# The first three normalisations of the last stage moved into the inverse transform's second half

**Profile.** One profiled execution on the slowest core, in us unless ns is written; L12 is line 12 of the kernel. 1 busy time (PEld: TensorE's weight loads), 2 busy tenths in 40 slices (PEclk: granted clock), 3 DMA queues, 4 the chain that ended last, 5 costly groups with the idle time before them and its releaser, 6 DMA issues.

```text
span 26634.2 us, 417659 instructions
## 1 busy us (share of the span) xinstructions
PE 22485.3 (84%) x126340; PEld 17192.7 (65%) x126340; DVE 18672.2 (70%) x22541; ACT 16109.8 (60%) x31745; POOL 15424.3 (58%) x7633
## 2 busy tenths in 40 slices
PE   7888888888888888888888888888888888888888
PEld 6566665666656666566665666656666566666666
DVE  7667676676766767667676676766767667676676
ACT  6565665656656566565665656656566565665655
POOL 5565565655656555565555555555555556555565
PEclk9999999999999999999999999999999999999999
DMA  1111111111111111111111111111111111101111
GB/s 21 37 26 37 24 25 37 26 37 24 25 37 26 37 24 25 37 26 37 24 25 37 26 37 24 25 37 26 37 24 25 36 26 37 29 22 36 26 37 31
DMA packets 952915, 796.01 MB, mean 30 GB/s; under 512 B 70450, under 2 KB 861138, under 8 KB 951604
## 3 DMA queue, kind: packets, MB, share of 16 engines
q1 hardware_dynamic: 951668, 780.04, 13.2%
HBM read 138.57 MB, written 134.22 MB: 10 GB/s over the span
## 4 chain that ended last, share of the span: by engine, by line
PE 39%; DVE 23%; ACT 15%; issue 10%; DMA 5%; SPq 4%; DVEq 2%; POOL 2%; ACTq 0%; POOLq 0%
DVE arena L953 5%; DVE parts L947 5%; DMA arena<-arena 4%; PE ps L369 3%; PE ps L337 3%; SPq L1320 3%; PE ps L1117 3%; PE ps L384 2%; DVE ps L500 2%; PE ps L420 2%; PE ps L621 2%; PE ps L1030 2%; PE ps L1032 2%; PE ps L1164 2%; ACT arena L427 2%
## 5 line engine op out<-in xcount | busy, mean ns | idle before, releaser
L993 POOL TENSOR_TENSOR arena<-arena 128x1152 f32<-128x1152 f32 x2080 | 5635.1, 2743 | 554.4 <-ACT arena L981 527.2
L1293 POOL TENSOR_TENSOR parts<-arena,vectors 64x520 fp32r<-64x520 f32 x2048 | 2917.6, 1425 | 4117.5 <-ACT parts L1178 4038.2
L581 POOL TENSOR_TENSOR arena<-arena 128x1024 f32<-128x1024 f32 x2048 | 3972.2, 1975 | 144.0 <-DVE arena L533 144.0
L569 POOL TENSOR_TENSOR arena<-arena 128x1024 f32<-128x1024 f32 x1024 | 2397.0, 2363 | 2382.7 <-ACT arena L447 2122.4
L981 ACT ACTIVATE arena<-ps 128x512 f32<-128x512 f32 (+1 forms) x6240 | 2773.6, 527 | 1644.7 <-DVE arena L953 1273.2
L947 DVE TENSOR_REDUCE parts<-ps 128x128 fp32r<-128x1152 f32 x2080 | 2842.5, 1367 | 376.4 <-PE ps L913 373.1
L913 PE MATMUL ps<-parts 128*128 128x128 f32 x18720 | 2765.3, 293 | 311.6 <-ACT parts L963 298.4
L953 DVE TENSOR_REDUCE arena<-arena 128x128 f32<-128x1152 f32 x2080 | 2835.6, 1363 | 1.0
L1117 PE MATMUL ps<-parts,w_conv 128*128 128x512 f32 x9216 | 2760.2, 445 | 10.8 <-DVE parts L1238 10.8
L913 PEld LDWEIGHTS ps<-parts 128*128 128x128 f32 x18720 | 2487.4, 199 | 342.0 <-ACT parts L963 301.1
L929 PE MATMUL ps<-tables,arena 128*128 128x128 f32 x18720 | 2417.1, 275 | 77.9 <-POOL arena L993 77.9
(11 more groups left out here) (172 smaller groups left out, 48911.5 us busy)
## 6 DMA issues: line engine op xcount, KB each, us to landing
arena<-arena SPq DMA_DIRECT2D x2048, 128.0 KB, 2.5
x_chan<-x_dram SPq DMA_DIRECT2D x512, 256.0 KB, 4.3
out_dram<-x_chan SPq DMA_DIRECT2D x512, 256.0 KB, 3.9
arena<-arena SPq DMA_DIRECT2D x384, 152.0 KB
arena<-arena SPq DMA_DIRECT2D x128, 384.0 KB, 8.4
arena<-arena SPq DMA_DIRECT2D x384, 108.0 KB, 2.6
arena<-arena SPq DMA_DIRECT2D x64, 512.0 KB, 5.1
arena<-arena SPq DMA_DIRECT2D x64, 480.0 KB, 7.1
```

The source lines that it names most:

```text
L569: pool.tensor_tensor(pr[:, QK_DVE + r], qs[:, r].unsqueeze(3).broadcast_to(shape), kf[:, QK_DVE + r].unsqueeze(2).broadcast_to(shape), ALU ...
L581: pool.tensor_tensor(pv[:, r], pb[:, r].unsqueeze(4).broadcast_to(shape), v[:, r].unsqueeze(2).broadcast_to(shape), ALU.mult).then_inc(s_p ...
L993: pool.tensor_tensor(d, e, win, ALU.mult).then_inc(s_filt_products, 1)
L1293: pool.tensor_tensor(lay3(XW2[mu % 2], XPW)[part_], x_rows, vec_of("unit")[part_].unsqueeze(2).broadcast_to([C, 4, XPW]), ALU.mult).then_i ...
```

**Starting point.**

- Time, median of three: 26648.38 us
- Profiled execution: 26636.11 us, span 26634.2 us
- TensorE (PE) busy: 22485.3 us, 84%
- VectorE (DVE) busy: 18672.2 us, 70%
- ScalarE (ACT) busy: 16109.8 us, 60%
- GpSimd (POOL) busy: 15424.3 us, 58%
- Chain that ended last: PE 39%, DVE 23%, ACT 15%, issue 10%, DMA 5%, the DMA queue of SyncE (SPq) 4%

**Computes.**

```python
        def layernorm(x, g, b):
            m = jnp.mean(x, axis=-1, keepdims=True)
            v = jnp.mean((x - m) ** 2, axis=-1, keepdims=True)
            return (x - m) / jnp.sqrt(v + 1e-05) * g + b
...
        filtered = fm * jnp.cos(fp) + 1j * (fm * jnp.sin(fp))
        fft_out = jnp.fft.irfft2(filtered, s=(h, w), norm='ortho')
        x = x + fft_out
        xn2 = layernorm(jnp.transpose(x, (0, 2, 3, 1)), norm2_g, norm2_b)
        xn2 = jnp.transpose(xn2, (0, 3, 1, 2))
        y = hardswish(dwconv3(conv1x1(xn2, ffn1_w), ffn_dw_w))
        s = jnp.mean(y, axis=(2, 3), keepdims=True)
        s = jax.nn.relu(conv1x1(s, se1_w, se1_b))
        s = hardsigmoid(conv1x1(s, se2_w, se2_b))
        y = y * s
        y = conv1x1(y, ffn2_w, ffn2_b)
        return x + y
```

**Patch.** The centre and variance matmuls and the scale become functions of their own. In the second half of the inverse transform, TensorE makes the centre of chunks 0, 1 and 2 behind its groups 3, 8 and 13, and their variance behind groups 4, 9 and 14; VectorE makes their scale behind its additions 7, 12 and 15. The last stage's own steps 0, 1 and 2 no longer hold that work on these two engines; ScalarE's program and the DMA queue's keep their order and their waits. Centre and variance use PSUM banks 6 and 7 in place of 0 and 1, for all 16 chunks. The two memsets that clear the padded image's borders stand behind VectorE's first addition, where they stood behind the last.

```diff
@@ e_pe
                 i.then_inc(s_idft_w_made, 1)
+                for stage, ready in ((centre4, CENTRED_AT), (variance4, VARIANCE_AT)):
+                    if k in ready:
+                        stage(pe, im, ready.index(k))
+
+        CENTRED_AT, VARIANCE_AT, SCALED_AT = (3, 8, 13), (4, 9, 14), (7, 12, 15)
@@ e_dve
                                   ALU.add).then_inc(s_x2_done, 1)
-
-            dve.memset(xpv[:, 0:H + 2:H + 1, :], 0.0).then_inc(s_image_borders_zeroed, 1)
-            dve.memset(xpv[:, 1:H + 1, 0:XPW:XPW - 1], 0.0).then_inc(s_image_borders_zeroed, 1)
-
+                if k == 0:
+                    dve.memset(xpv[:, 0:H + 2:H + 1, :], 0.0).then_inc(s_image_borders_zeroed, 1)
+                    dve.memset(xpv[:, 1:H + 1, 0:XPW:XPW - 1], 0.0).then_inc(s_image_borders_zeroed, 1)
+                if k in SCALED_AT:
+                    n = SCALED_AT.index(k)
+                    scale4(dve, im, n, n, 0)
+
+        BANK_CEN4, BANK_VAR4 = 6, 7
+        NEARLY = 3
+
+        def centre4(pe, im, k):
+            pe.wait_ge(s_x2_done, im * NCH + k + 1)
+            if later(k):
+                pe.wait_ge(s_scaled4, im * NCH + k)
+            pe.matmul(bank(BANK_CEN4), CEN, XC[:, bass.ds(k * CH, CH)], start=True, stop=True).then_inc(s_centred4, 1)
+
+        def variance4(pe, im, k):
+            pe.wait_ge(s_square4, im * NCH + k + 1)
+            pe.matmul(bank(BANK_VAR4), ONE, SQE, start=True, stop=True).then_inc(s_var4, 1)
+
+        def scale4(dve, im, k, u, rnd):
+            dve.wait_ge(s_rstd4, im * NCH + k + 1)
+            if later(k, 2):
+                r = rnd - 1 if u < 2 else rnd
+                dve.wait_ge(s_rows_moved[(u - 2) % 4], (im * (NCH // 4) + r + 1) * 64)
+            dve.scalar_tensor_tensor(out=XNE[u % 2], in0=bank(BANK_CEN4), scalar=vec_of("n2g"), in1=RSE, op0=ALU.mult,
+                                     op1=ALU.mult).then_inc(s_scaled4, 1)
@@ f_pe, step
-                norm = not isinstance(k, int) or k < NCH
+                norm = not isinstance(k, int) or NEARLY <= k < NCH
                 first, second = convs(k)
                 if norm:
                     pe.wait_ge(s_x2_done, (im + 1) * NCH)
-                    if later(k):
-                        pe.wait_ge(s_scaled4, im * NCH + k)
-                    pe.matmul(bank(0), CEN, XC[:, bass.ds(k * CH, CH)], start=True, stop=True).then_inc(s_centred4, 1)
+                    centre4(pe, im, k)
                 for m, y in first:
                     conv(m, first_bank(m, u), y)
                 if norm:
-                    pe.wait_ge(s_square4, im * NCH + k + 1)
-                    pe.matmul(bank(1), ONE, SQE, start=True, stop=True).then_inc(s_var4, 1)
+                    variance4(pe, im, k)
...
@@ f_dve, step
-                norm = not isinstance(k, int) or k < NCH
+                norm = not isinstance(k, int) or NEARLY <= k < NCH
...
                 if norm:
-                    dve.wait_ge(s_rstd4, im * NCH + k + 1)
-                    if later(k, 2):
-                        r = rnd - 1 if u < 2 else rnd
-                        dve.wait_ge(s_rows_moved[(u - 2) % 4], (im * (NCH // 4) + r + 1) * 64)
-                    dve.scalar_tensor_tensor(out=XNE[u % 2], in0=bank(0), scalar=vec_of("n2g"), in1=RSE, op0=ALU.mult,
-                                             op1=ALU.mult).then_inc(s_scaled4, 1)
+                    scale4(dve, im, k, u, rnd)
```

More of the change, by code:

```diff
@@ L1190, in step @@
                     act.wait_ge(s_centred4, im * NCH + k + 1)
-                    act.activation(SQE, bank(0), ACT.Square).then_inc(s_square4, 1)
+                    act.activation(SQE, bank(BANK_CEN4), ACT.Square).then_inc(s_square4, 1)
                 for m, y in second:
@@ L1204, in step @@
                     act.wait_ge(s_var4, im * NCH + k + 1)
-                    act.activation(RSE, bank(1), ACT.Ln, bias=vec_of("eps")).then_inc(s_ln4, 1)
+                    act.activation(RSE, bank(BANK_VAR4), ACT.Ln, bias=vec_of("eps")).then_inc(s_ln4, 1)
                     act.wait_ge(s_ln4, im * NCH + k + 1)
```

**After the run.** New time over old: 0.9875, so faster.

The changed kernel took 26323.93 us (median of four, 26299.64 to 26325.79) against 26649.64 us for the kernel before (26640.81 to 26661.99). The ratio is 0.9875, 95% interval [0.9858, 0.9892]: 326 us less, 10.2 us per image. The forecast was 26376 us.

A forecast was written before the change was run, and what follows sets the result against it. The inverse's second half was taken as TensorE-bound, then a chain of waits up to the first convolution; starting that 8.5 us earlier per image saves 272 us over 32 images: 26648 - 272 = 26376 us, range 26300 to 26450 us.

The forecast's parts named there:

- What sets the end there: Before the first convolution, TensorE nearly empty: a chain of normalisation steps, copies and row copy sets the end, later steps following.
- Two and a half normalisations out of the chain: The change takes two and a half normalisations out of that chain, putting their matmuls into the inverse's TensorE-bound second half.
- The insertions' price: In the inverse's second half, four matmul pairs of 1.13 us stand ahead of addition 12's group, 4.5 us together.
- The stall: In the inverse's second half, chunk 1's centre waits for chunk 0's scale behind addition 7, adding 0.9 us.
- From addition 12 to the scale: Addition 12 starts at 685.7 us and takes 0.69 us; chunk 1's scale starts near 686.5 us, against 695.23 us before.
- The borders: The memsets clearing the padded image's borders, 0.55 us, fit into VectorE's slack.
- The clock: Stalls between inserted matmuls could halve the clock in the inverse's second half: up to 14.6 us added, 26840 us; slower chance 0.02.

**Why the prediction was right, and which term was mis-sized.**

The main cause of the gain: the chain from chunk 1's scale through its copies to the first convolution starts 9.88 us earlier in each image, because chunk 1 is normalised beside the inverse transform and the borders are clear by then. Chunk 1's scale starts 16.95 us after the start of the inverse's second half, against 26.83 us before; 32 times 9.88 us is 316 us, and the kernel became 326 us faster (26649.64 to 26323.93 us, ratio 0.9875, interval [0.9858, 0.9892]).

- *What sets the end there.* The prediction held that a chain of waits, and no engine's work, leads to the first convolution: chunk 1's scale, its copies, the convolution's row copy, chunk 2's Ln, Exp and scale. This was right: the stretch from scale to scale is 8.80 us in the traces before and after. With only chunks 0 and 1 normalised early the kernel took 26297.06 us, no slower than with three, and chunk 3's centre stood at the same 26.64 us behind the half's start. With chunk 0 alone early it took 26465.25 us, where an equal third of the gain would have given 26540 us.
- *"Two and a half normalisations out of the chain."* The sum used chunk 1's scale alone, so it did not suffer, but the words gave the third too much: with chunk 2's in its old place its variance ended at 688.60 us, ahead of the row copy at 689.43 us, which waited for the copies of chunk 1.
- *The insertions' price.* This term was mis-sized. A centre or a variance shows in the trace as a pair of matmuls. The prediction charged each inserted pair 1.13 us, which is how long a pair lasts when nothing follows it. Inside the stream the next matmul starts 0.86 us after the first centre and 0.93 us after its variance (668.40 to 669.26 and 670.15 to 671.08 us), and 0.93 and 0.92 us after the second ones (675.45 to 676.38 and 677.28 to 678.20 us). The four pairs ahead of chunk 1's scale cost 3.64 us and not 4.5 us. With one normalisation early, centre and variance together lengthened the half by 1.77 us, not 2.26 us. The Trainium skill, "TensorE: Matmul & The Clock Gate", section "Step-by-step: what each phase is for", says that the drain of one matmul overlaps the fill of the next, so that a matmul alone takes longer than one in a stream. This trace agrees: 1.13 us for a pair that nothing follows, 0.86 to 0.93 us from start to start inside the stream.
- *The stall.* The prediction added 0.9 us for chunk 1's centre waiting on chunk 0's scale. Addition 12 came 16.35 us after the half's start, against 680.32 - 668.40 = 11.92 us before: 4.43 us later, of which 3.64 us are the four pairs, which leaves 0.79 us. This held.
- *From addition 12 to the scale.* The prediction took 0.8 us; the trace shows 0.60 us (681.08 to 681.68 us). With 0.9 us of the pairs, 0.1 us of the stall, and 0.2 us lost in rounding the sum down from 8.7 to 8.5 us, this is the difference of 1.4 us per image between 8.5 and 9.88 us. Over 32 images that is 44 of the 54 us by which the gain exceeded the forecast of 272 us; the other 10 us are inside the spread of the runs.
- *The borders.* The prediction only said that the memsets fit into VectorE's slack. They do, but their place is a condition of most of the gain: with all three normalisations early and the memsets behind the last addition the kernel took 26587.81 us, 65 us less than before in place of 326. The copies then waited for the second memset at 688.05 us, although chunk 1 was ready at 683.78 us. The same memsets moved early in the kernel before changed nothing (ratio 0.9998, [0.9989, 1.0008]).
- *The clock.* The feared loss, half speed inside the inverse's second half, did not come: the granted clock was 1.00 from 668 to 686.4 us, at 2.4 GHz, with stalls of 0.64 us ahead of the second and the third centre. The last stage still starts near the 1.2 GHz level (a mean of 0.55 from 689 to 696 us). That cost no more than before: from chunk 3's centre to chunk 15's it is 111.77 us before and 111.88 us after, the mean of the 32 images. The other PSUM banks of centre and variance, which the change gave to all 16 chunks, bring nothing there either.

**What to carry to other kernels.**

When a stage starts with a chain of short waits behind a stage that is bound by one engine, find the link from which the chain has a fixed length (here chunk 1's scale, 8.8 us ahead of chunk 2's) and move only what stands ahead of that link; what ends before a DMA that the chain waits for costs nothing where it is, as chunk 2's centre and variance did here. Move the conditions of that link with it: a cheap clear that gated the copies decided about four fifths of this gain (65 of 326 us were left with the clear in its old place), and moving it was worth nothing by itself. The Trainium skill, "Perfetto Trace Analysis", section "Optimization Strategy", suggests interleaving stretches of a kernel that are bound by different engines. This case agrees, although the later stretch was bound by a chain of waits and not by one engine: 326 us were gained while the stretch bound by TensorE became 7.1 us longer per image (its last addition at 21.68 us in place of 14.60 us), 5.5 us of it for the six inserted pairs and 1.6 us for the two stalls.

**What was not expected of the hardware.**

- Small insertions into a busy TensorE were cheaper than their records: the pairs recorded with 1.02 to 1.10 us took 0.86 to 0.94 us of the stream from start to start.
- Four DMA issues by one queue weighed as much as the wait for the last one to land: in the chain they follow each other every 0.78 us (683.33, 684.11, 684.89 us) and take 2.48 us from the end of the bias at 683.19 us, the last one lands 2.51 us after its issue is done at 685.67 us, and two chunks waiting at once put eight of them into the chain (688.66 us to the row copy at 697.01 us).
